# Attention and feed-forward block on one core: bias product of 512 columns at the head of a unit, third quad written out, the path's closing jump moved ahead of two feed-forward products

**Profiler page.** One profiled execution on the slowest core, in us unless ns is written; L12 is line 12 of the kernel. 1 busy time (PEld: TensorE's weight loads), 2 busy tenths in 40 slices (PEclk: granted clock), 3 DMA queues, 4 the chain that ended last, 5 costly groups with the idle time before them and its releaser, 6 DMA issues.

```text
span 474.1 us, 15075 instructions
## 1 busy us (share of the span) xinstructions
PE 419.1 (88%) x5926; PEld 282.1 (60%) x5926; DVE 390.1 (82%) x637; ACT 311.4 (66%) x357; POOL 75.6 (16%) x95
## 2 busy tenths in 40 slices
PE   0999986899999999999998998998998966898966
PEld 0666654466666666666666666666666624475654
DVE  4389999888887879779779679779779786999974
ACT  1356675566879656756755755756656464889876
POOL 2075544900000120020120020120020010000000
PEclk9999999899999999999999999999999986999999
DMA  7700020511111111111111111111110000001001
GB/s 232 175 1 2 0 68 11 205 35 57 46 46 58 47 35 57 46 38 55 36 43 60 36 36 57 45 36 46 35 36 24 1 1 4 1 22 46 24 24 66
DMA packets 27308, 22.41 MB, mean 47 GB/s; under 512 B 7216, under 2 KB 26740, under 8 KB 27252
## 3 DMA queue, kind: packets, MB, share of 16 engines
q1 hardware_dynamic: 25840, 21.59, 14.1%
q10 hardware_dynamic: 1412, 0.01, 0.2%
HBM read 6.91 MB, written 2.10 MB: 19 GB/s over the span
## 4 chain that ended last, share of the span: by engine, by line
PE 47%; DVE 21%; ACT 15%; issue 13%; ACTq 2%; DMA 1%; DVEq 1%
PE sc L1420 11%; DVE arena L672 8%; PE heads L1437 5%; ACT arena L1132 5%; PE heads L1438 4%; PE heads L1439 4%; PE by L1480 3%; PE heads L1300 3%; PE sc L1309 2%; ACT qq L1215 2%; PE sc L1533 2%; ACT qq L1207 2%; ACT kk L1199 2%; ACT kk L1188 1%; PE sc L1572 1%
## 5 line engine op out<-in xcount | busy, mean ns | idle before, releaser
L1132 ACT ACTIVATE arena<-sc,kb 128x1024 f32<-128x1024 f32 x160 | 169.8, 1113 | 90.0 <-PE sc L1420 89.8
L672 DVE SCALAR_TENSOR_TENSOR arena<-arena 128x1024 bf16<-128x1024 f32 x160 | 193.5, 1243 | 33.7 <-ACT arena L1132 33.6
L1437 PEld LDWEIGHTS heads<-v,arena 128*128 128x128 bf16 x1280 | 117.3, 97 | 49.1 <-issue 36.5
L1437 PE MATMUL heads<-v,arena 128*128 (+1 forms) x1280 | 131.3, 194 | 11.9 <-DVE arena L672 9.2
L1438 PE MATMUL heads<-v,arena 128*128 (+1 forms) x1280 | 129.4, 195 | 0.0
L1439 PE MATMUL heads<-v,arena 128*128 (+1 forms) x1280 | 128.8, 192 | 0.0
L1420 PE MATMUL sc<-qs,kst 64*128 64x512 f16 x960 | 118.9, 380 | 7.3 <-issue 5.8
L1438 PEld LDWEIGHTS heads<-v,arena 128*128 128x128 bf16 x1280 | 118.5, 97 | 0.4
L1439 PEld LDWEIGHTS heads<-v,arena 128*128 128x128 bf16 x1280 | 118.7, 99 | 0.0
L1420 PEld LDWEIGHTS sc<-qs,kst 64*128 64x128 f16 x960 | 42.3, 94 | 52.8 <-issue 13.9
L484 POOL TENSOR_SCALAR frs<-fmv 128x2 f32<-128x2 f32 x8 | 6.9, 867 | 165.9 <-DVE fmv L796 165.9
(11 more groups left out here) (206 smaller groups left out, 588.6 us busy)
## 6 DMA issues: line engine op xcount, KB each, us to landing
kst<-kk SPq DMA_DIRECT2D x80, 128.0 KB, 2.0
xs<-in_x SPq DMA_DIRECT2D x8, 256.0 KB, 6.5
qs<-qq SPq DMA_DIRECT2D x16, 128.0 KB, 2.1
out<-cbuf SPq DMA_DIRECT2D x7, 256.0 KB, 2.1
xs<-in_ctx SPq DMA_DIRECT2D x6, 256.0 KB, 7.2
xs<-in_L_ffn_w SPq DMA_DIRECT2D x1, 1024.0 KB, 5.6
cbuf<-in_L_ffn_w SPq DMA_DIRECT2D x1, 1024.0 KB, 8.0
arena<-in_L_xattn_W_kv SPq DMA_DIRECT2D x1, 512.0 KB, 5.6
```

What stands on the lines that cost most here:

```text
L672: e.scalar_tensor_tensor(out=rest[:, j, :, :], in0=prob[:, j, :, :], scalar=SHRINK, in1=probh[:, j, :, :], op0=ALU.mult, op1=ALU.subtract) ...
L1132: a_.activation(prob[:, j, :, :], sc[j % 2][:, :, :], ACT.Exp, bias=kb[:, bass.ds(i * QUAD + j, 1)]).then_inc(exp_done[j], 1)
L1437: t_.matmul(o, hi, row[:, 0:OW], start=first and sub == 0, stop=False, skip_group_check=True)
```

**Starting point.**

- time, median of 3 runs: 476.81 us (474.34 to 477.75)
- profiled execution, its own time / span: 476.18 us / 474.1 us
- PE (TensorE) busy: 419.1 us (88%)
- DVE (VectorE) busy: 390.1 us (82%)
- ACT (ScalarE) busy: 311.4 us (66%)
- chain that ended last: PE 47%, DVE 21%, ACT 15%, issue 13%
- PEclk, slices 33 and 34 of 40: 8 and 6 tenths (9 in nearly all others)

**Task.**

```python
def xattn(x, latents, mask, ...):       # x: context, latents: normalized input rows
    q = ln @ W_q
    k, v = split(concat([xn @ W_kv, ln @ W_kv], axis=1))
    qn, kn = rmsnorm(q, q_gamma) * SCALE, rmsnorm(k, k_gamma)        # 4 heads of 64
    sim = where(full_mask, einsum('bhid,bhjd->bhij', qn, kn), neg)
    out = einsum('bhij,bhjd->bhid', softmax(sim), v)
    return out.reshape(b, nl, INNER) @ W_out + b_out

def ffn(x, w1, conv_w, conv_b, w2):     # bit_linear: 8-bit rows, ternary weights
    h = bit_linear(x, w1)               # 256 -> 1024
    h = silu(depthwise_conv1d(h, conv_w, conv_b))   # three taps along the rows
    return bit_linear(h, w2)            # 1024 -> 256

x = x + xattn(ctx, layernorm(x), mask, ...)
x = x + ffn(layernorm(x), ...)
```

**Change tried.** The bias row is held twice, so that one product covers both row tiles (512 columns). In a unit it is issued in quad 0, behind the scores of tiles 2 and 3 and ahead of the wait for the heads; in the late blocks behind the transposes of the heads. The third quad of a unit is written out, and so are quads 1 and 2 of the first pass and quad 1 of the second; the loops begin one place later. `hidden(1, 1)` and `hidden(1, 2)` move from both branches to behind their join. GpSimd makes one more copy of the bias row, ahead of the units.

```diff
--- before.py
+++ after.py
@@ -504,7 +504,8 @@
                     last = g.tensor_scalar(bparts[:, i, :], bparts[:, i, :], ident[0:3, i:i + 1], None, ALU.mult)
                 step(last)
                 step(g.tensor_tensor(bparts[:, 0, :], bparts[:, 0, :], bparts[:, 1, :], ALU.add))
-                g.tensor_tensor(bparts[:, 3, :], bparts[:, 0, :], bparts[:, 2, :], ALU.add).then_inc(s["bias_ready"], 1)
+                step(g.tensor_tensor(bparts[:, 3, :], bparts[:, 0, :], bparts[:, 2, :], ALU.add))
+                g.tensor_copy(bparts[:, 2, :], bparts[:, 3, :]).then_inc(s["bias_ready"], 1)
 
             split_bias()
             with pool.Fori(0, NCH - 1) as c:
@@ -1439,11 +1440,14 @@
                         mm = t_.matmul(o, lo, row[:, 0:OW], start=False, stop=last_tile, skip_group_check=True)
                 return mm
 
-            def quad(c, hp, unit, n, i, first, nxt, shifted, between=None):
+            def quad(c, hp, unit, n, i, first, nxt, shifted, between=None, ahead=None):
 
 
                 score(c, hp, n, 2, shifted)
                 score(c, hp, n, 3, shifted)
+                if ahead is not None:
+                    wait(pe, "x1_ready", ahead)
+                    bias_first(ahead)
                 if first:
                     wait(pe, "heads_done", unit)
                 if first and isinstance(unit, int) and unit == 0:
@@ -1470,14 +1474,14 @@
                         last = t_.transpose(rows_bank(b)[0][:, (t * KD + k) * P:(t * KD + k + 1) * P], ost[:, t, k * P:(k + 1) * P], ident[:, :])
                 last.then_inc(s["ot_ps"], 1)
 
+            def bias_first(b):
+                t_.matmul(rows_bank(b)[1], one16[0:3, :], bparts[:, 2:4, :].rearrange("p a d -> p (a d)"), start=True, stop=False, skip_group_check=True)
+
             def out_project(b):
                 pe.wait_ge(s["ot_ready"], b + 1)
-                wait(pe, "x1_ready", b)
-                pe.wait_ge(s["bias_ready"], 1)
-                for t in range(2):
-                    t_.matmul(rows_bank(b)[1][:, t * D:(t + 1) * D], one16[0:3, :], bparts[:, 3, :], start=True, stop=False)
+                for t in range(2):
                     for k in range(KD):
-                        last = t_.matmul(rows_bank(b)[1][:, t * D:(t + 1) * D], ot[:, t, k, :], wout[:, k, :], start=False, stop=(k == KD - 1))
+                        last = t_.matmul(rows_bank(b)[1][:, t * D:(t + 1) * D], ot[:, t, k, :], wout[:, k, :], start=False, stop=(t == 1 and k == KD - 1), skip_group_check=True)
                 last.then_inc(s["y_ps"], 1)
 
             def transpose_rows(b):
@@ -1497,7 +1501,9 @@
                 for hp in range(HP):
                     base = nq * hp
                     quad(0, hp, hp, base, 0, True, None, shifted, (last_keys, 1) if hp == 0 and not shifted else None)
-                    with pe.Fori(1, nq - 1 - hp) as i:
+                    for i in range(1, 3 - hp):
+                        quad(0, hp, hp, base + i, i, False, None, shifted)
+                    with pe.Fori(3 - hp, nq - 1 - hp) as i:
                         quad(0, hp, hp, base + i, i, False, None, shifted)
                     if hp == 1:
                         transpose_weights(0)
@@ -1507,15 +1513,18 @@
                     if hp == 0:
                         weights_total()
 
+                pe.wait_ge(s["bias_ready"], 1)
+
                 def unit(cc, hp, nxt):
                     c = cc + 1
                     b = cc * HP + hp
                     base = nq * (b + HP)
-                    quad(c, hp, b + HP, base, 0, True, None, shifted)
+                    quad(c, hp, b + HP, base, 0, True, None, shifted, ahead=b)
                     pe.wait_ge(s["wt_ready"], 4)
                     transpose_heads(b)
                     quad(c, hp, b + HP, base + 1, 1, False, None, shifted, (out_project, b))
-                    with pe.Fori(2, nq - 1) as i:
+                    quad(c, hp, b + HP, base + 2, 2, False, None, shifted)
+                    with pe.Fori(3, nq - 1) as i:
                         quad(c, hp, b + HP, base + i, i, False, None, shifted)
                     quad(c, hp, b + HP, base + nq - 1, nq - 1, False, nxt, shifted, (transpose_rows, b)).then_inc(s["out_ready"], 1)
 
@@ -1596,14 +1605,14 @@
                     for k in range(KD):
                         last = t_.transpose(rows_bank(b)[0][:, (t * KD + k) * P:(t * KD + k + 1) * P], att[:, b * 2 + t, k * P:(k + 1) * P], ident[:, :])
                 last.then_inc(s["ot_ps"], 1)
+                bias_first(b)
 
             def late_project(i):
                 b = NB - 2 + i
                 pe.wait_ge(s["ot_ready"], b + 1)
                 for t in range(2):
-                    t_.matmul(rows_bank(b)[1][:, t * D:(t + 1) * D], one16[0:3, :], bparts[:, 3, :], start=True, stop=False)
                     for k in range(KD):
-                        last = t_.matmul(rows_bank(b)[1][:, t * D:(t + 1) * D], ot_late[i][:, t, k, :], wout[:, k, :], start=False, stop=(k == KD - 1))
+                        last = t_.matmul(rows_bank(b)[1][:, t * D:(t + 1) * D], ot_late[i][:, t, k, :], wout[:, k, :], start=False, stop=(t == 1 and k == KD - 1), skip_group_check=True)
                 last.then_inc(s["y_ps"], 1)
 
             def late_rows_first(i):
@@ -1634,8 +1643,6 @@
                 hidden(0, 6)
                 hidden(0, 7)
                 hidden(1, 0)
-                hidden(1, 1)
-                hidden(1, 2)
 
             with pe.If(find_largest < 1):
                 attention(False)
@@ -1644,6 +1651,8 @@
                 largest_scores()
                 attention(True)
                 first_block()
+            hidden(1, 1)
+            hidden(1, 2)
             late_rows_first(0)
             hidden_edges(1)
             late_rows_first(1)
```

**Effect.** Run time went down by 1.6%.

| | before | after |
|---|---|---|
| time, median of 4 runs | 476.62 us (474.34 to 477.75) | 468.82 us (467.08 to 469.80) |
| ratio to before, 95% interval | | 0.9842 (0.9810 to 0.9873) |
| profiled execution, span | 474.1 us | 466.0 us |

The account below looks back on a forecast made before the run. TensorE was to bound attention from a unit's head to its second quad's projection, then VectorE; the first feed-forward block, a VectorE wait, then a fetch. 1.8 + 0.3 + 0 + 2.5 + 0.4 = 5.0 us off 476.8: 471.8 us, range 469.4 to 475.2.

Parts of the forecast that it names:

- The bias term: Attention, six units: two bias products ahead of each projection leave the path, 2.5 us in all, counted as 1.8 us.
- the price: Ahead of each unit's projection: two bias products at 0.21 us each on the chain of waits, 0.42 us a unit.
- the deduction: At the units' tails: VectorE takes some of the 2.5 us bias gain back, leaving 1.8 us.
- the product of 512 columns: Head of each unit: one bias product fits where TensorE waits for the heads, 0.33 us each, 2.0 us over six.
- The late blocks: Late blocks: two bias products become one, still on the path, 0.2 to 0.4 us for both together, summed as 0.3.
- The third quad: Units' third quad: without the loop's 0.21 us back jump, the saving ends as a longer wait for VectorE, 0 us.
- The jump: First feed-forward block: jump moves into TensorE's 4.71 us wait, 2.8 us saved less up to 0.5 us, summed as 2.5.
- a clock that comes back sooner: First feed-forward block: one gap fewer may bring the clock back sooner, 0 to 1 us, summed as 0.4 us.

**Why the prediction was right in its direction and wrong in its size.**

The main cause of the 7.8 us is the bias product, and most of that is not the product but its height. With the bias products alone put back the kernel took 473.88 us, 5.1 us more by the medians and 4.1 us by the ratios to before (0.9929 against 0.9842), and the six units lost their 0.73 us each again, 4.4 us together. With the bias products in their old place, as many as before, but with weights of 128 rows instead of 3, the kernel took 468.97 us, as little as the changed one. So the move to the head of the unit, and making one product of two, were not needed for most of the gain (they bring 0.14 us a unit, which the late blocks lose again); to get rid of weights of three rows between weights of 128 was.

**The bias term was the step that failed.** The prediction took the two bias products off the path of six units. It priced them at 0.21 us each, as the chain of waits shows them, and cut the sum to 1.8 us in all, because VectorE was to take some back. It measured 4.4 us. First, the price: the stretch from the last value product to the first score shrank from 2.67 to 1.93 us. Of the 0.74 us, 0.59 us are the cost of passing four times between weights of 128 and of 3 rows; part of it showed in the rows of the products beside the bias product, whose group of four took 1.06 us instead of 0.87 us. The two products' own rows held 0.42 us of the 0.74 us; the other 0.32 us stood in rows that stay. The Trainium skill says in "TensorEngine Tiling (Array Packing)", Tiling Modes, that changing the tiling mode, and not just the tile, drains TensorE; the runs here agree in so far as four changes of the height cost 0.59 us, 0.15 us each on average. Whether a product of three rows counts as another mode the page does not say, and no run here tells; the runs show only what the height costs. Second, the deduction: VectorE took nothing back. Its work at a unit's tail starts with the sum that this projection delivers, so that work starts earlier too, and every event of the unit behind it moved by the same 0.73 us. That the product of 512 columns fits into the wait at the head of the unit was right: the head took 3.83 us with it and 3.82 us without.

**The late blocks** were forecast at 0.3 us, for two products that become one. They brought 0.2 us net, in another way. The two late projections shrank from 2.44 to 1.73 us each. But the new bias products, still of three rows, stand among the transposes of the heads, and the stretch from these transposes to hidden(0,3) grew from 0.91 to 1.79 us. So hidden(0,3) and VectorE's late work came only 2.87 us earlier, and 0.54 us of the 0.77 us won first were given back before hidden(1,1).

**The third quad** was forecast at nothing, and that held. With the loops alone put back the kernel took 469.13 us, the scores after the jump back came 0.24 us later, and the next ones at the same time.

**The jump** was forecast at 2.9 us: it moves into TensorE's wait for VectorE, 2.5 us for the stall behind it and 0.4 us for a clock that comes back sooner. That the stall hides in VectorE's wait was right: moved alone in the kernel before, the jump took the 2.80 us of issue away, and the kernel took 2.1 us less (0.9956, 0.9939 to 0.9972). What the forecast had wrong is what the stall hangs on. Adding 32 transposes that never run to the branch not taken, with the jump left where it was, took the same stall away and gave the same 0.9956. And with the jump alone put back into the changed kernel only 0.86 us of the stall returned. So the place of the code sets the length of the stall, and a change of the code's length can move it; that what counts is where the next block of instructions begins behind the jump's target is the reading that fits the fetches. In the changed kernel the new code had already moved the stall away in good part, and the moved jump took the rest, at 1.8 us by the medians, though the intervals of those two ratios (0.9871 and 0.9842) overlap. That 2.9 us lies near what was gained there is in part luck. The Trainium skill says in "Runtime: NRT & Kernel Launch", Instruction fetch mechanics, that instructions come in blocks of 16 KiB and that a jump to a block not held waits for a fetch; the trace agrees, with two fetches of instructions, 0.03 MB together, one in a jump of 3.77 us and one behind it. That a second stall can follow a few instructions behind the target is what these runs add.

**The sum.** 5.0 us were forecast, 8.06 us lie between the profiled executions: 4.4 us in the units for 1.8, 0.2 us for 0.3 in the late blocks, 4.1 us around and behind the jump for 2.9 (2.80 us of stall, the rest with products that ran at a higher clock), less 0.7 us by which the units started later (attention started 1.07 us later, and its first two passes gave 0.36 us back). No run shows that this start is the change's: in the traces of all the other changed kernels attention also started 0.65 to 1.31 us later than in the one trace of before, latest with the jump alone moved, where nothing that is executed ahead of attention was changed.

What stays open: how much of the clock's 1.3 us belongs to the change. From hidden(1,1) to the first transposes of rounded rows the kernels without a stall took 12.40 to 14.11 us, the changed one 12.89 us and the same code with only the loops put back 13.76 us; and the changed kernel's own executions went from 467.08 to 469.80 us as their mean granted clock fell from 0.989 to 0.982. One trace of each kernel does not tell the change's share from the execution's. Open is also what each part of the change did to the place of the code behind the jump.

**What to carry to other kernels.**

When a small product stands between large ones, read the whole stretch from the last large product ahead of it to the first behind, and compare it with a stretch without: a product with weights of few rows can cost in its neighbours' rows nearly as much as in its own (0.32 us beside 0.42 us here), and padding the weights with zeros to full height may bring as much as moving it. A stall in issue a few instructions behind a taken jump may be one of code placement: look for instruction fetches beside it, add code that never runs to see whether it moves, and do not credit or blame the edit that happened to move it. Before a microsecond is put down to the clock, compare several executions of one kernel.

**What the runs showed of the hardware that was not expected.**

- Changes between weights of 128 rows and of 3 rows cost TensorE 0.59 us for four of them in one projection, and two products of three rows among the transposes of the late blocks made that stretch 0.88 us longer; passing from float16 value products to float32 W_out products at full height cost nothing that shows (0.03 us from start to start).
- The taken jump of TensorE at the end of the branch took 3.77 us in the kernel before, with one instruction fetch in it (3.3 to 5.0 us in the others), and two transposes later 2.80 us more went with a second one. A short jump back in a loop cost 0.17 to 0.21 us.
- TensorE's granted clock fell from the upper of its levels (2.4 GHz) to the lower (1.2 GHz) in a wait of 4.25 to 4.71 us, or up to some 1.2 us behind it, in every kernel here. How much of the next 20 us it stayed there differed (mean 0.66 to 0.83), also between the kernels with the dead code and with the jump moved, whose waits ahead of it were both 4.71 us.
